# Attention across heads: softmax on compact scores, weights turned by VectorE, and values by head through memory

**Profiler page.** One profiled execution on the slowest core, in us unless ns is written; L12 is line 12 of the kernel. 1 busy time (PEld: TensorE's weight loads), 2 busy tenths in 40 slices (PEclk: granted clock), 3 DMA queues, 4 the chain that ended last, 5 costly groups with the idle time before them and its releaser, 6 DMA issues. The chain is left out here.

```text
span 7093.6 us, 118134 instructions
## 1 busy us (share of the span) xinstructions
PE 6740.7 (95%) x32880; PEld 5395.7 (76%) x32881; DVE 4252.1 (60%) x5790; ACT 2327.4 (33%) x3591; POOL 1733.7 (24%) x2033
## 2 busy tenths in 40 slices
PE   5799999999999969999988999979999999999998
PEld 2578888878888858887876777757888888888886
DVE  8676666666676746666654433435655655665654
ACT  5232323222232225555552222222322222232322
POOL 0333333333333300000000000003434333343343
PEclk9899999999999979999999999989999999999999
DMA  8888897888988821111112222256666666667664
GB/s 288 191 176 174 168 193 156 179 173 169 193 176 184 177 80 46 49 47 44 50 64 98 106 103 106 106 136 177 178 172 181 168 173 171 176 176 182 179 179 127
DMA packets 589817, 1041.86 MB, mean 147 GB/s; under 512 B 42161, under 2 KB 444081, under 8 KB 577200
## 3 DMA queue, kind: packets, MB, share of 16 engines
q1 hardware_dynamic: 462464, 663.56, 38.2%
q0 software_dynamic: 108864, 344.03, 18.7%
q10 hardware_dynamic: 18432, 33.56, 1.3%
HBM read 756.83 MB, written 306.71 MB: 150 GB/s over the span
## 5 line engine op out<-in xcount | busy, mean ns | idle before, releaser
L744 POOL DMA_INDIRECT m_xg<-normalized_rows,m_x_at x1080 | 1107.2, 1025 | 474.5 <-issue 227.8
L76 PE MATMUL m_ps_g<-m_w_hi,m_x_hi 128*128 128x512 f32 x2112 | 861.3, 408 | 84.8 <-DVE m_x_lo L981 80.4
L76 PE MATMUL m_ps_o<-m_w_hi,m_m_hi 128*128 128x512 f32 x2112 | 841.9, 399 | 16.9 <-DVE m_m_lo L1018 11.5
L78 PE MATMUL m_ps_o<-m_w_hi,m_m_lo 128*128 128x512 f32 x2112 | 841.2, 398 | 0.0
L77 PE MATMUL m_ps_o<-m_w_lo,m_m_hi 128*128 128x512 f32 x2112 | 840.4, 398 | 0.0
L77 PE MATMUL m_ps_g<-m_w_lo,m_x_hi 128*128 128x512 f32 x2112 | 839.6, 398 | 0.0
L78 PE MATMUL m_ps_g<-m_w_hi,m_x_lo 128*128 128x512 f32 x2112 | 838.7, 397 | 0.0
L78 PE MATMUL m_ps_u<-m_w_hi,m_x_lo 128*128 128x512 f32 x2112 | 837.8, 397 | 0.0
L76 PE MATMUL m_ps_u<-m_w_hi,m_x_hi 128*128 128x512 f32 x2112 | 837.5, 397 | 0.0
L77 PE MATMUL m_ps_u<-m_w_lo,m_x_hi 128*128 128x512 f32 x2112 | 837.0, 396 | 0.0
L887 ACT CAST m_w_hi<-m_turned_gate_down 128x1024 fp32r<-128x1024 f32 x512 | 500.0, 1047 | 810.6 <-PE m_ps_o L78 702.8
(11 more groups left out here) (267 smaller groups left out, 12259.3 us busy)
## 6 DMA issues: line engine op xcount, KB each, us to landing
m_nat_gate_down<-n_L_ffn_gate_weight_dram SPq DMA_DIRECT2D x264, 512.0 KB
m_nat_up<-in_L_ffn_up_weight_dram SPq DMA_DIRECT2D x264, 512.0 KB, 13.7
m_nat_gate_down<-n_L_ffn_down_weight_dram SPq DMA_DIRECT2D x128, 512.0 KB, 15.2
turned_down_weights<-m_turned_gate_down SPq DMA_DIRECT2D x32, 2048.0 KB, 17.4
m_turned_gate_down<-turned_down_weights SPq DMA_DIRECT2D x32, 2048.0 KB, 8.7
attention_weights<-s_prob_t ACTq DMA_DIRECT2D x128, 256.0 KB, 2.1
v_prob_t<-attention_weights SPq DMA_DIRECT2D x32, 1024.0 KB, 5.7
m_xg<-normalized_rows,m_x_at POOLq DMA_INDIRECT x1080
```

Of the source, the lines that this page charges most:

```text
L76: nc.tensor.matmul(out, x_hi, w_hi, start=start, stop=False)
L78: return nc.tensor.matmul(out, x_lo, w_hi, start=False, stop=stop)
L744: nc.gpsimd.indirect_dma_start(xg[:, t.par, b * 256:(b + 1) * 256], None, self.xn.rearrange("n (a h) -> (n a) h", a=4), bass.IndirectOffse ...
```

**Timings so far.**

| what | value |
|---|---|
| median of 3 runs | 7098.22 us (7097.46 to 7100.58) |
| the profiled execution | 7095.32 us, span 7093.6 us |
| TensorE busy over the span | 6740.7 us (95%) |
| VectorE, ScalarE busy over the span | 4252.1 us (60%), 2327.4 us (33%) |
| scores pass, 3200 to 3300 us: TensorE, VectorE, ScalarE busy | 100.00, 66.52, 54.20 us |
| values pass, 4100 to 4300 us: TensorE, VectorE, ScalarE busy | 193.69, 82.77, 58.35 us |
| residual adds of the values pass | 32, the first at 3800.1, the last at 4723.8 us (29.8 us apart on average) |
| values pass, issue to landing: weights 1024 KB, residual rows 512 KB | 5.6 us, 6.3 us |
| values pass, issue to landing: output 512 KB, normalized rows 512 KB | 2.6 us, 3.0 us |

**Reference program.**

```python
b, s, _ = x.shape                                # x is the normalized input
q = (x @ wq.T).reshape(b, s, H, HD)              # H = 16, HD = 64
k = (x @ wk.T).reshape(b, s, H, HD)
v = (x @ wv.T).reshape(b, s, H, HD)
q = apply_rope(q, inv_freq)
k = apply_rope(k, inv_freq)
scores = jnp.einsum('bshd,bstd->bsht', q, k) / jnp.sqrt(jnp.float32(HD))
weights = jax.nn.softmax(scores, axis=-1)
attn = jnp.einsum('bsht,bstd->bshd', weights, v)
return attn.reshape(b, s, HIDDEN) @ wo.T
```

**Change tried.** Scores pass: the masked block (now times 1 or 0) is summed over its 8 groups of columns into a compact 128 x 16 x 16 array; maximum, exponential, sum and division run on that; VectorE spreads it to two copies and turns it in blocks of 32x32 with one instruction. The weights stored are 256 KB per tile. The pass also stores the high and low parts of the turned x, 1 MB per tile. TensorE's four items that turned the weights are gone.

Values pass: the parts of x are loaded in place of x, so norm, turn and split are gone. The values go by row to memory and come back with (token, head) on the partitions, in place of both turns. The loaded weights are expanded by VectorE against a block mask. TensorE attends ahead of slots 4 and 5 in place of 6 and 7.

```diff
@@ scores pass, sync @@
+                def store_parts(t):
+                    sp.wait_ge(xlo_done, t.n + 1)
+                    for kept, part in zip(self.x_parts, (x_hi, x_lo)):
+                        sp.dma_start(row(kept, t.n), part[t.par][:].rearrange("p k t -> p (k t)").bitcast(F32)).then_inc(x_out[t.par], 16)
+                def store(n):
+                    sp.wait_ge(prob_done, n + 1)
+                    sp.dma_start(row(self.attn, n), prob_t[:]).then_inc(pt_stored, 16)
@@ scores pass, tensor @@
-                    else:
-                        g = s - TB - 4
-                        pe.wait_ge(prob_done, n * 4 + (g + 1))
...
-                        for q in range(4):
-                            mm = nc.tensor.transpose(ps_b[s % 2][:, q * P:(q + 1) * P], prob[g][:, q, :], self.ident[:])
-                        mm.then_inc(pt_done, 1)
@@ scores pass, scalar @@
+                def exp(n):
+                    act.wait_ge(shifted, n + 1)
+                    nc.scalar.activation(compact[:], compact[:], ACT.Exp, scale=HD ** -0.5).then_inc(exp_done, 1)
@@ scores pass, vector @@
+                def take(n, g):
+                    dve.wait_ge(sc_done, n * 4 + (g + 1))
...
+                    nc.vector.tensor_tensor(own[:].rearrange("p (q c) -> p q c", q=4),
+                                            ps_b[g % 2][:].rearrange("p (q c) -> p q c", q=4),
+                                            mask[:].unsqueeze(1).to_broadcast([P, 4, P]), ALU.mult).then_inc(masked, 1)
...
+                    nc.vector.tensor_reduce(compact[:, g * 4:g * 4 + 4, :],
+                                            own[:].rearrange("p (q t h) -> p q h t", q=4, h=HEADS), AX.X,
+                                            ALU.add).then_inc(reduced, 1)
...
+                    nc.vector.transpose(prob_t[:], spread[:].rearrange("p g t h -> p (g t h)")).then_inc(prob_done, 1)
                 def back(n, x_next):
...
                     x_next()
...
+                    for g in range(4):
+                        take(n, g)
+                    to_peak(n)
+                    weights(n)
@@ values pass, sync @@
+                def load(t, first=False):
                     if not first:
-                        sp.wait_ge(norm.done, n)
-                    sp.dma_start(xt[:], row(x1_tiles, n)).then_inc(x_in, 16)
+                        sp.wait_ge(v_done, t.n - 1)
+                    for kept, part in zip(self.x_parts, (x_hi, x_lo)):
+                        sp.dma_start(part[t.par][:].rearrange("p k t -> p (k t)").bitcast(F32), row(kept, t.n)).then_inc(x_in[t.par], 16)
                 def finish(n, first=False):
                     if not first:
-                        self.hold(sp, a_done, n * 2)
+                        self.hold(sp, p_done, n * 2)
                         sp.wait_ge(x2_stored, n * 16)
-                    sp.dma_start(prob_t[:].rearrange("p g t h -> p (g t h)"), row(self.attn, n)).then_inc(p_in, 16)
+                    sp.dma_start(blocks[:].rearrange("p g c -> p (g c)"), row(self.attn, n)).then_inc(p_in, 16)
                     sp.dma_start(res[:], row(x1_tiles, n)).then_inc(r_in, 16)
@@ values pass, tensor @@
+                def attend(n, b, first=False):
+                    pe.wait_ge(vals_in, n * 16 + 16)
+                    pe.wait_ge(p_done, n * 2 + (b + 1))
...
+                    for q in range(8):
+                        g = b * 8 + q
+                        for par in range(2):
+                            mm = nc.tensor.matmul(ps_b[b][par * HD:(par + 1) * HD, q * HD:(q + 1) * HD], vals[:, g, :],
+                                                  prob_t[:, g, :, par::2], start=True, stop=True)
+                    mm.then_inc(a_done, 1)
...
-                        if not first:
-                            item(t.n - 1, s, isinstance(t.n, int) and t.n == 1)
+                        if not first and s in (4, 5):
+                            attend(t.n - 1, s - 4, isinstance(t.n, int) and t.n == 1)
...
-                    if not last:
-                        turn_x(t.n + 1)
                     if not first:
                         project(t.n - 1)
@@ values pass, scalar @@
                     nc.scalar.copy(rows[:], ps_v[:]).then_inc(rows_done, 1)
+                    act.wait_ge(rows_done, n + 1)
+                    act.dma_start(row(v_tiles, n), rows[:]).then_inc(rows_out, 16)
+                    act.wait_ge(rows_out, n * 16 + 16)
...
+                    act.dma_start(vals[:], heads).then_inc(vals_in, 16)
@@ values pass, vector @@
+                def expand(n):
+                    dve.wait_ge(p_in, n * 16 + 16)
...
+                    for b in range(2):
+                        at = slice(b * 8, b * 8 + 8)
+                        nc.vector.tensor_tensor(prob_t[:, at, :, :].rearrange("p g (a t) h -> p g a (t h)", a=4),
+                                                blocks[:, at, :].unsqueeze(2).to_broadcast([P, 8, 4, Q]),
+                                                quad[:].unsqueeze(1).to_broadcast([P, 8, 4, Q]), ALU.mult
+                                                ).then_inc(p_done, 1)
                 def tile(t):
-                    normalize(t.n + 1)
+                    expand(t.n - 1)
                     back(t.n - 1)
-                    x_parts(t.n + 1, 1 - t.par)
                     residual(t.n - 1)
```

More of the change, by code:

```diff
@@ L174, in build @@
             self.x1 = self.x1_slots[0:N, :]
-            self.attn = dram("attention_weights", (NT, P, HEADS * P))
+            self.attn = dram("attention_weights", (NT, P, HEADS * Q))
             self.turned_down = dram("turned_down_weights", (E, P, 8 * BANK))
+            self.x_parts = [nc.dram_tensor(f"attention_x_{part}", (NT, P, D), F32).ap() for part in ("hi", "lo")]
+            self.v_rows = dram("value_rows", (N, D))
             self.out_rows = self.out.rearrange("b s h -> (b s) h")
@@ L1131, in scores_pass @@
             qk_t = [sb(f"{m}_t", [HD, P, HEADS]) for m in "qk"]
[L1133 to L1136, removed]
+            own = sb("own", [P, BANK])
+            two = sb("two", [P, 2, HEADS])
+            compact = sb("compact", [P, HEADS, HEADS])
+            peak = sb("peak", [P, HEADS])
             total = sb("total", [P, HEADS])
+            spread = sb("spread", [P, HEADS, 2, HEADS])
+            prob_t = sb("prob_t", [P, HEADS * Q])
             ps_x = self.ps(ctx, "s_ps_x", [P, DB, P])
@@ L1161, in load, with tile @@
                     sp.dma_start(xt[t.par][:], row(x_tiles, t.n)).then_inc(x_in[t.par], 16)
+                def store_parts(t):
[5 more added lines that the diff above has]
+                    sp.dma_start(row(self.attn, n), prob_t[:]).then_inc(pt_stored, 16)
                 load(At.const(0), True)
                 load(At.const(1), True)
-                pairs(sp, 2, NT - 1, load)
+                load(At.const(2))
+                store_parts(At.const(0))
+                store_parts(At.const(1))
+                def tile(t):
+                    load(At(t.n + 2, None, t.par))
+                    store_parts(At(t.n + 1, None, 1 - t.par))
+                    store(t.n - 1)
+                tile(At.const(1))
+                pairs(sp, 2, NT - 3, tile)
+                store_parts(At.const(NT - 1))
+                store(NT - 3)
+                store(NT - 2)
+                store(NT - 1)
+                for q in x_out:
+                    sp.wait_ge(q, NT * 16)
+                sp.wait_ge(pt_stored, NT * 16)
             def t_source(b):
@@ L1196, in item @@
                         mm.then_inc(t_done, 1)
-                    elif s < TB + 4:
+                    else:
                         g0 = (s - TB) * 4
@@ L1235, in tile @@
                             mm.then_inc(k_done, 1)
-                        if not first:
+                        if not first and s < TB + 4:
                             item(t.n - 1, s, isinstance(t.n, int) and t.n == 1)
@@ L1246, in _ @@
                 tile(At.const(NT - 1), last=True)
-                for s in range(16):
+                for s in range(TB + 4):
                     item(NT - 1, s)
@@ L1251, in _, with x_parts @@
             def _(act):
-                def x_parts(n, par):
+                def x_parts(n, par, half=0):
                     act.wait_ge(xt_done, n + 1)
+                    if not (isinstance(n, int) and n < 2):
+                        act.wait_ge(x_out[par], half * 32)
                     nc.scalar.copy(x_hi[par][:], ps_x[:]).then_inc(xhi_done, 1)
@@ L1262, in copy_t @@
                                        ps_b[b % 2][0:HD, :].rearrange("d (h t) -> d h t", h=4)).then_inc(t_copied, 1)
[L1264 to L1280, removed]
+                def exp(n):
+                    act.wait_ge(shifted, n + 1)
+                    nc.scalar.activation(compact[:], compact[:], ACT.Exp, scale=HD ** -0.5).then_inc(exp_done, 1)
                 def back(n, x_next):
-                    first = isinstance(n, int) and n == 0
```

(169 more changed lines are left out.)

71 lines of the change are left out of this document (19 added, 52 removed).

**After the run.** New time over old: 1.0032, so close to no change.

The changed kernel takes 7120.77 us (median of 8 runs, 7113.43 to 7127.08) against 7097.35 us before (8 runs, 7093.51 to 7100.58): the ratio is 1.0032, 95% interval 1.0022 to 1.0043, about 23 us slower. The two profiled executions have spans of 7125.4 and 7093.6 us, 31.8 us apart and not 23, since that of the changed kernel is its slowest run.

A forecast was written before the change was run, and what follows sets the result against it. TensorE was taken to bound both passes before, a late-weights loop the values pass after; -59 +22 +64 -9 = +18 us gave 7116 us, 8 times in 10 between 7050 and 7175.

The forecast's parts named there:

- The scores pass: Scores pass, TensorE at 100%: four items of four transposes go, 1.84 us for each of 32 tiles, -59 us.
- VectorE's chain: Scores pass: VectorE's new chain is no longer than the old and ends before its results are wanted.
- The stall: Values pass: expanded weights ready at 11.4 us, TensorE arrives at 5.5, so it stalls 5.9 us per tile.
- The loop without clock: Values pass: stall, two attends, four slots and output projection make 30.5 us per tile against 29.8, +22 us over 32 tiles.
- The clock: Values pass: matmuls behind a stall run at half clock, priced at an estimated 2 us per tile, +64 us.
- The start of the values pass: Values pass start: shorter without a norm and a turn, which gives 9 us back.
- -59 +86 -9: Whole kernel: -59 scores pass, +22 longer values loop and +64 clock, -9 shorter start; forecast sum +18 us.
- The way to the other side: Values pass: clock holds through most stalls, load lands in 2.5 us, kernel ends about 7045 us; faster in general had 0.28.

**Why the prediction was right, and where its steps were off.**

**The main cause.** The change makes the kernel about 23 us slower because the values pass became a loop through a late load: TensorE waits 5.6 us in each tile for weights that are asked for only behind the norm of the tile before and then still have to be expanded by VectorE, and runs at half clock after the wait. A tile went from 29.8 to 32.66 us, +89 us, more than the 61 us that the scores pass and the shorter start give. With that one 256 KB load issued earlier, and nothing else changed, the kernel took 6931.5 us where the kernel before took 7083.7 on the same chip (ratio 0.9785, against 1.0032 for the changed kernel), with a wait of 1.56 us and 26.6 us per tile. Of the 6.06 us that a tile lost by it 4.0 are the earlier start of the attending matmuls, 2.05 the clock, which held.

**The scores pass: 59 us were to be gained, about 54 were.** The forecast was 1.84 us per tile for four items of transposes, TensorE being without a gap. A tile went from 33.57 to 31.87 us, so 1.69 us, and TensorE stayed busy for 200.00 of 200 us. The miss of 0.15 us per tile matches the pace of the projection matmuls (0.2312 us between starts before, 0.2327 after, 96 of them), which the forecast took as fixed. In the values pass a slower pace came from tiles that had moved in memory; whether it did in the scores pass was not tried.

**VectorE's chain: called no longer than the old; it is 0.3 us longer.** VectorE was busy 133 of 200 us before and 142 after, with shorter tiles, 22.3 and 22.6 us per tile. The forecast had no term for one member, the sum over the 8 groups of columns, which reads SBUF in steps of 64 bytes: 1030 ns against 687 for the maximum over neighbours, four times a tile. The operation is not the reason, since over 256 neighbours sum and maximum both take 0.42 us in the changed kernel; that it is the steps is likely, but no run changed them alone. It cost nothing, since TensorE never waited for it. The Trainium skill ("SBUF — State Buffer", "Door 1: The DMA port swizzle (why `[64,N]` ≈ `[32,N]`)") states that an access which crosses to a new 16-byte line of SBUF pays for it. By that rule such a sum is slow, and the trace agrees, with 1030 against 687 ns.

**The stall: 5.9 us forecast, 5.6 measured.** The sum was 6.9 us from the projection's end to the issue of the load, 3 for the load, 1.2 for the first half of the expansion and 0.3 of handover, 11.4 in all, against 5.5 us of other work. Measured from the residual add, which starts 0.2 us behind the projection's end: 6.65, 3.09 and 1.36, 11.1 in all, so 11.3 on the forecast's count. With the attend put back ahead of slots 6 and 7 the wait fell to 2.7 us and the ratio to 0.9895, so moving it two slots forward, in front of a result that comes late, was by itself a loss.

**The loop without clock: 30.5 us forecast, 30.6 measured** in the kernel whose wait was filled with 20 useless matmuls, against 29.8 before. Two small errors partly cancelled in it. The chain up to the attend was 0.1 us shorter than thought, and the work behind it took 19.3 us in place of 19.1, since the projection matmuls started 0.234 us apart, where 0.229 was taken from before. With the tiles of the pass at their old places in SBUF and PSUM it was 0.229 again and a tile took 32.3 us, not 32.66; with only the PSUM banks restored it stayed at 0.234 and 32.57. So 0.3 to 0.4 us of a tile come from where the tiles lie, and no step of the forecast had that. Over the pass that makes about 10 us; the whole kernel with the old places had a ratio of 1.0021 against 1.0032, about 8 us, and these intervals overlap.

**The clock: 2 us per tile forecast, 2.05 measured.** Filled waits took a tile from 32.66 to 30.61 us, and the attending matmuls from 1.97 to 1.16 us, with the loop otherwise as it was (ratio 0.9953). The forecast had only two tiles of the kernel before to go by, whose matmuls had run at half clock, and that its estimate came out to 0.05 us is luck: 2.05 is an average over tiles that paid from 1.3 to 3.3 us. Had the waits been near 2.7 us, the term would have been too large. In the kernel that attends ahead of slots 6 and 7, 8 of 30 tiles kept the full clock and took 27.9 us, 12 paid 1.2 to 2.0 us and 10 paid about 2.7. At 5.6 us the clock fell in every tile. The Trainium skill ("TensorE: Matmul & The Clock Gate", "HAM oscillation — how this bites in real kernels") describes this: a wait for a load in every iteration lets the clock fall to 1.2 GHz each time anew, and the next burst of matmuls starts at that level. By that rule the price is paid in every tile of the loop and not once, and the trace agrees, with attending matmuls of 1.97 us behind the wait and a mean granted clock of 0.89 to 0.95 in each tile of the changed kernel.

**The start of the values pass: 9 us forecast, 7 measured.** From the last split of its weights to the first matmul of the values it took 13.7 us before and 6.4 after, since the load, norm, turn and split of x no longer stand there, but only the load of its parts. With the 53.6 us of the scores pass that makes the 61 us up to the first residual add.

**The sum: +18 us forecast, +23 measured** by the medians. The terms were -59 +86 -9. The two profiled executions show -54 +89 -7 and 4 us that arose ahead of both passes, 32 in all, since they lie 8 us further apart than the medians. No term is off by more than 6 us. The way to the other side (the clock holds and the load lands sooner, 7045 us) did not come: the load landed in 3.0 us, and the clock fell at every wait.

**What to carry to other kernels.**

When work leaves the busiest engine, ask which loop then closes: follow the last result of one tile to the first need of the next, add up its hops, and compare with the work that is left to cover it. A load whose buffer is long free belongs ahead of the stores in the queue's order, not behind them; here that was worth 2.5% of the kernel. And price a wait of TensorE twice, once for its length and once for the clock behind it: filling such a wait with useless matmuls tells in one run how much of the loss is clock.

**What the runs showed of the hardware.**

- The pace of the same matmuls depends on where their tiles lie: 0.229 to 0.230 us between starts with the old places, 0.234 with the new, a difference of 2%. The PSUM banks alone made none, so the places in SBUF are part of it. Which of the operands it is, and which addresses are good, is open.
- Waits of TensorE of 1.54 to 1.64 us never dropped the clock in 30 tiles, and waits of 5.4 us and more always did. Of 30 waits between 2.57 and 3.23 us 22 did, and the length did not decide: one of 2.60 us did and one of 3.23 us did not. In some tiles the clock fell only after TensorE had worked at full clock for about a microsecond, so the first matmuls behind a wait do not tell. With waits in that range the time of a tile jumps (27.8 to 30.7 us within one run).
- The trip of 512 KB of values to memory by rows and back by head (2.6 us to land, then 4.2 us with 256-byte pieces) cost the kernel nothing in the loop, since it lies under the projection by wo, 11.2 us long; only the first tile waited for it, 4.8 us.
